# A graph layer with layer norm on eight cores: the rows of adj's pieces interleaved sixteen at a time in DRAM

## What was changed

A piece of adj is still 128 rows of the same length at the same place in DRAM, and each partition receives the same data. Only the order of the rows within the piece is new. Before, row p of the piece belonged to partition p. Now partition p = 8 * ring + turn reads row 16 * turn + ring, with ring from 0 to 15 and turn from 0 to 7. The host writes the rows in that order, and the source of the load becomes a view with three dimensions. The loads of x and h and the store are as they were.

```diff
 KS = N // P
+RINGS = 16
+TURNS = P // RINGS
 HALVES = 2
...
                 if what == "x":
                     source = x[i]
                 else:
-                    source = adj[P * (ENDS[i] - columns(PIECES[i])):P * ENDS[i]].rearrange("(p w) -> p w", p=P)
+                    source = adj[P * (ENDS[i] - columns(PIECES[i])):P * ENDS[i]].rearrange("(turn ring w) -> ring turn w", turn=TURNS, ring=RINGS)
                 sp.dma_start(raw_of(load), source).then_inc(landed[load], 16)
...
-        pieces = [turned[k:k + blocks, :, gs[0]:gs[-1] + 1, row:row_end].transpose(1, 0, 2, 3, 4).ravel()
+        pieces = [turned[k:k + blocks, :, gs[0]:gs[-1] + 1, row:row_end].transpose(1, 0, 2, 3, 4)
+                  .reshape(RINGS, TURNS, -1).transpose(1, 0, 2).ravel()
                   for gs, k, blocks, (row, row_end) in PIECES]
```

## The computation

```python
# x: 8192 x 128, adj: 8192 x 8192, h: 8192 x 128, all float32
ALPHA = 0.1
y = (1.0 - ALPHA) * (adj @ x) + ALPHA * h
out = _layernorm(x + y, axis=-1)   # (v - mean) / sqrt(var + 1e-5)
```

## Baseline

| what | value |
|---|---|
| time, median of 3 | 136.22 us (136.09 to 137.08) |
| profiled execution, span of the slowest core (core 4) | 134.4 us |
| spans of the eight cores in that execution | 131.9 to 134.4 us |
| busy: PE, DVE, ACT | 106.6, 95.4, 83.2 us |
| moved by DMA | 38.88 MB in 12,103 packets, mean 289 GB/s |
| load and store queue, share of 16 DMA engines | 90.1% |
| share of loads of adj in the chain that ended last | 75% |
| HBM read, written | 38.27 MB, 0.52 MB |

### One profiled run, no edit

The page is one execution under the profiler, slowest core; times in us unless marked ns, Lnnn a source line. Parts: engine busy times, 40 slices in busy tenths (PEclk is TensorE's granted clock), DMA queues, the critical chain, the costliest instruction groups (busy, mean ns, idle before and its releaser), DMA issues.

```text
span 134.4 us, 1355 instructions; the slowest of 8 cores (131.9 to 134.4 us)
## 1 busy us (share of the span) xinstructions
PE 106.6 (79%) x426; PEld 76.8 (57%) x426; DVE 95.4 (71%) x117; ACT 83.2 (62%) x102; POOL 0.7 (1%) x7
## 2 busy tenths in 40 slices
PE   0357785998789879897799997997788879899930
PEld 0124554676567657666567884665546556677920
DVE  0323385689959676877779886796777787799871
ACT  4431524857675754746588576657567488769951
POOL 2000000000000000000000000000000000000000
PEclk9999999599999999999999999999999999999996
DMA  4999999999999999999999999999999999992022
GB/s 102 221 241 316 360 307 327 339 357 335 307 339 318 350 296 355 307 337 333 333 325 320 348 328 310 362 324 330 316 305 282 321 343 326 307 272 109 5 80 78
DMA packets 12103, 38.88 MB, mean 289 GB/s; under 512 B 1344, under 2 KB 1600, under 8 KB 10304
## 3 DMA queue, kind: packets, MB, share of 16 engines
q1 hardware_dynamic: 12096, 38.80, 90.1%
HBM read 38.27 MB, written 0.52 MB: 289 GB/s over the span
## 4 chain that ended last, share of the span: by engine, by line
DMA 75%; PE 9%; DVE 4%; ACT 3%; SPq 3%; issue 2%; ACTq 0%; DVEq 0%
DMA raw<-adj 75%; PE acc L435 5%; ACT head L302 3%; PE tail L435 3%; SPq L218 3%; DVE rest L399 3%; PE rows L476 1%; DVE stats L339 1%; DVE last_t L407 0%; ACT normed L272 0%; ACT half_std L253 0%; ACTq L123 0%; DVE mean_var L343 0%; DVE rstd L370 0%; DVE inverse L354 0%
## 5 line engine op out<-in xcount | busy, mean ns | idle before, releaser
L399 DVE TENSOR_TENSOR rest<-raw,head 128x512 fp32r<-128x512 f32 (+3 forms) x65 | 77.3, 1207 | 30.3 <-ACT head L302 19.6
L302 ACT CAST head<-raw 128x512 fp32r<-128x512 f32 (+3 forms) x65 | 67.2, 1036 | 44.4 <-DMA raw<-adj 43.5
L435 PE MATMUL acc<-head,x_head 128*128 128x512 f32 x122 | 47.0, 446 | 22.3 <-ACT head L302 14.8
L435 PEld LDWEIGHTS acc<-head,x_head 128*128 128x128 f32 x122 | 22.1, 197 | 40.6 <-ACT head L302 31.1
L435 PE MATMUL acc<-head,x_rest 128*128 128x512 f32 x122 | 42.9, 413 | 0.0
L435 PE MATMUL acc<-rest,x_head 128*128 128x512 f32 x122 | 39.1, 407 | 0.0
L435 PEld LDWEIGHTS acc<-head,x_rest 128*128 128x128 f32 x122 | 24.5, 201 | 5.0
L435 PEld LDWEIGHTS acc<-rest,x_head 128*128 128x128 f32 x122 | 24.1, 197 | 5.6 <-DVE rest L399 0.2
L399 DVE TENSOR_TENSOR x_rest<-raw,x_head 128x512 fp32r<-128x512 f32 x16 | 11.0, 686 | 4.7 <-ACT x_head L302 4.7
L302 ACT CAST x_head<-raw 128x512 fp32r<-128x512 f32 x16 | 9.8, 614 | 2.0 <-DMA raw<-x 2.0
L435 PE MATMUL tail<-head,x_rest 128*128 128x256 f32 x12 | 2.7, 282 | 0.0
(11 more groups left out here) (29 smaller groups left out, 17.6 us busy)
## 6 DMA issues: line engine op xcount, KB each, us to landing
raw<-adj SPq DMA_DIRECT2D x14, 1024.0 KB, 21.1
raw<-adj SPq DMA_DIRECT2D x22, 512.0 KB, 17.7
raw<-adj SPq DMA_DIRECT2D x27, 256.0 KB, 12.7
raw<-x SPq DMA_DIRECT2D x16, 256.0 KB, 17.4
residual<-h SPq DMA_DIRECT2D x1, 512.0 KB, 11.2
out<-normed SPq DMA_DIRECT2D x2, 256.0 KB, 2.1
raw<-adj SPq DMA_DIRECT2D x2, 128.0 KB, 11.1
```

The lines of the kernel that those rows point to most:

```text
L302: nc.scalar.copy(head_of(load), raw_of(load)).then_inc(head_ready, 1)
L399: nc.vector.tensor_tensor(rest_of(load), raw_of(load), head_of(load).bitcast(fp32), ALU.subtract).then_inc(rest_ready, 1)
L435: last = nc.tensor.matmul(bank, x_part[:, (first + j) * F:(first + j + 1) * F], moving[:, j * width + cols.start:j * width + cols.stop], s ...
```

## Timing with the edit

New time over old: 1.394, so slower.

The changed kernel takes 190.07 us against 136.45 us for the kernel before in the same runs: a ratio of 1.394, 95% interval 1.387 to 1.401. It is much slower. The ratio leaves out one of the four runs of the changed kernel, 194.04 us, which fell in a slower state that some runs of any kernel show. The profiled execution has a span of 186.9 us on its slowest core (core 7), and the eight cores lie between 172.5 and 186.9 us.

A forecast was written before the change was run, and what follows sets the result against it. Transfers were taken to set the pace from 11.70 to 114.62 us, then TensorE's backlog and the closing steps. Half a per cent better rate gives 0.5 us, so 136.22 becomes 135.7 us, range 132.2 to 138.3.

The forecast's parts named there:

- Only addresses differ: In the loads of adj: same bytes, row lengths, packets, casts and matmuls expected; only the rate counts, likeliest unchanged or slightly better.
- if each engine serves eight neighbouring partitions: In the loads of adj: on this condition, an engine's next row lies sixteen rows on and the engines work within sixteen rows.
- A fourfold change of that distance moves it by 4% at most: In three stretches before the change: engines 64, 32 and 16 KB apart, rates 332, 329 and 319 GB/s; little effect expected.
- Neighbouring rows fall on the same part of the memory: In adj's transfers: sixteen engines queue there, rate falls 3%, ending at about 139.3 us; slower by over 1%: 0.20.
- Where the path lies, and what is hidden: Transfers hold 11.70 to 114.62 us, then TensorE's backlog; slower issuing hides behind a 1 MB load's 21.1 us in the queue.

## Review

### Why the prediction was wrong

**The main cause.** The new source pattern, with 16 as its outermost dimension, slowed nearly every transfer of adj: 8 KB packets took a median of 605 ns in place of 309 ns, and the rate in the stage of 8 KB rows fell from 332 to 196 GB/s. On the chain that ended last, the stretch from the first long transfer to the last one took 153.2 us in place of 102.9, 50.3 us of the 52.5 us by which the span grew. The order of the rows in DRAM, which the change was written for, is not what did most of it: with the new pattern but the old order of rows (and small gaps) the kernel took 176.01 us against 132.69 us, 1.326 times the time of before. That the pattern does this by changing which partitions the sixteen engines write at the same time is inferred, as follows.

**Why the shape of the pattern decides.** Four facts from runs, with the rate of the slowest core from 25 to 45 us, unless said otherwise:
- The pattern with 16 outermost moved 221 GB/s when one unused row followed every sixteen (median 8 KB packet 598 ns), and 224 GB/s with rows in the old order (589 ns). The plain pattern with rows 16 apart moved 344 GB/s. The addresses in DRAM matter little.
- A pattern of three dimensions with 128 outermost moved 329 GB/s. The third dimension as such is not the cause.
- The old plain pattern in the old order, issued as two transfers for partitions 0 to 63 and 64 to 127, moved 220 GB/s, with 8 KB packets of 591 ns. How a load is split by partitions is enough to bring the loss.
- Issued as three transfers for partitions 32 to 95, 0 to 31 and 96 to 127, it moved 232 to 283 GB/s on the eight cores, against 204 to 232 with two transfers: on most cores a part of the loss came back when half of the bytes went to a middle block.

An explanation that fits all four is this, and it is inferred: the engines reach the destination through ports, a port feeds about one engine at full speed, and in the slow kernels two engines share each port that is in use while the other half of the ports idles. Twice 309 ns is 618 ns, near the 605 ns of the changed kernel and the 598, 589 and 591 ns of the three runs above near 220 GB/s, and 16 engines that each move 8,192 bytes in 605 ns make 217 GB/s. In that stage the DMA share on the slowest core of these four slow kernels is 1.02 to 1.03: all engines had packets in hand the whole time, so fewer engines at full speed is not the explanation.

The Trainium skill, page "SBUF — State Buffer", section "Door 1: The DMA port swizzle", gives the port table: partitions 0 to 3 and 32 to 35 share a port, 64 to 67 and 96 to 99 another, and the lower 64 partitions reach only half of the ports. The loads issued for partitions 0 to 63 and 64 to 127 agree, with 220 GB/s against 332. By that table, sixteen blocks of eight partitions put the engine that begins at partition 0 and the one that begins at partition 32 on one port, then both on the next one, and so on: eight ports with two engines each. That the outermost 16 gives each engine eight neighbouring partitions is inferred: the page does not say it, and no record names a packet's engine or port.

**"Only addresses differ."** The step of the prediction that failed is this one. It held that with the same bytes, row length and packets only the rate at new addresses was in question, a matter of 0.5 to 3 us, and so it put the new form of the source at nothing, save for the time to issue it. Bytes and packets were indeed the same (12,103 packets in both). But the change lengthened the stretch of transfers by 50.3 us, and the new form alone, with the old order of rows, cost 43.3 us of time. By the explanation above, its outermost dimension also fixes how a load is dealt out to the engines. The prediction wrote "if each engine serves eight neighbouring partitions", and went on to take engines eight rows apart for the state before the change. No row shows that split, and if sharing of ports is the cause, the 309 ns of the kernel before speak against it.

**"A fourfold change of that distance moves it by 4% at most."** This was said of the rate and the distance between the engines' rows. As far as the step from row to row goes, little loss from distance held: with the plain pattern and a row step of 128, 64 and 32 KB the kernel took 133.65 us against 132.69 us. The Trainium skill, page "DMA: Bandwidth & Descriptors", section "Latency and other measured facts", gives copies whose rate falls with row steps of large powers of two, from 207 GB/s at 512 KiB to 103 GB/s at 4 MiB. At 128 KB and less this run shows no such loss. The argument was right and answered the wrong question.

**"Neighbouring rows fall on the same part of the memory", 139.3 us.** This was the strongest way to a slower time that the prediction named, and it lay above the stated range, which ended at 138.3 us. The side was right, mechanism and size were not: the term was 3 us, and the new pattern with the rows back in the old order lost 176.01 - 132.69 = 43.3 us.

**Where the path lies, and what is hidden.** That transfers of adj hold the chain until the last pieces, and that TensorE's backlog ends the kernel, was right before and after. Issuing became slower, for unchanged loads too: the one load of h (start us, us), before and after:

```profile
3.06 0.43 SPq L220 DMA_DIRECT2D residual<-h  x1
...
3.75 0.58 SPq L222 DMA_DIRECT2D residual<-h  x1
```

It stayed hidden in the main: the queue's issuing fills most of the chain's first 12 us after the change, yet the first long transfer starts at 12.17 us, where it started at 11.70 us, and later a 1 MB load lands only 36.7 us after its issue.

**What stays open.** The ports are argued and not seen: the rate with the middle block favours them, on most cores, over the rival that any transfer of fewer than 128 partitions is slow, and the time of that run does not. The changed kernel took 1.394 times the time of before, the pattern with the gap row 1.337 times, with the old order of rows 1.326 times. The remaining 4 to 5% may belong to neighbouring rows at a step of exactly 16; the changed kernel's 8 KB packets have a longer tail (95% below 871 ns, against 662 and 659 ns). The two ratios are from single runs, and this part was not isolated.

### What to carry to other kernels

A load's access pattern can decide more than where it reads; here it seems to decide which engine writes which partitions. Keep the 128 partitions as the outermost dimension of both sides in one transfer: a source rearranged to 16 outermost took the rate from 332 to 196 GB/s with not one byte or packet changed, and a split of each load into two halves of the partitions took it to 220 GB/s. In a profile, the sign is a DMA share near 1 with the same data packets and a lower rate: then look at the packets' duration against their undisturbed time. Here it grew by a factor near 2 (605 against 309 ns), and the order of the rows in DRAM was not the main cause.

### What the hardware showed that was not expected

- Two transfers of 64 partitions each are not as good as one of 128: 180.93 against 134.90 us, though rows and bytes are the same (one single run each).
- Short rows suffer less: 4 KB packets went from 159 to 272 ns in the median (1.71 times), 2 KB packets from 84 to 126 ns (1.5 times). That the engines drift out of step more easily with short rows is a guess; no run tested it.
- Issuing is not always hidden: at three transfers for each load, 0.42 to 0.58 us each, the queue could no longer fill the engines with pieces of 256 KB, and the rate fell from 263 GB/s to between 107 and 170 GB/s in the last slices before the end of the loads.
